# Attention and gate on one core: TensorE's order of work in rounds of two units, with both PV products at the end

## The diff under test

TensorE walks through the 12 units of a step two at a time. A round has the first score group of the second unit, a pair of maxima, the second group, the Q/K or V product, a pair of maxima, both score groups of the next round's first unit, a pair of maxima, and then PV of both units. ScalarE empties the bank of the Q/K or V product after the second exponential of a unit instead of after the first, and the bank of the transposed maxima one unit later.

```diff
-FILL = {0: ("qk", 0), 2: ("qk", 1), 4: ("qk", 2), 6: ("qk", 3), 7: ("neg",), 8: ("v", 0), 10: ("v", 1)}
+FILL = {0: ("qk", 0), 2: ("qk", 1), 4: ("qk", 2), 6: ("qk", 3), 8: ("v", 0), 10: ("v", 1)}
+NEG_FILL, NEG_EMPTY = 7, 9
...
-                for n in range(NU):
-                    todo = maxes_of(n, plan.near, plan.far)
-
-                    def scores(pair):
-                        if n < NU - 1:
-                            score_part(trip, u, n + 1, pair)
+                for n in range(0, NU, 2):
+                    todo = maxes_of(n, plan.near, plan.far) + maxes_of(n + 1, plan.near, plan.far)
+
+                    def scores(m, pair):
+                        if m < NU:
+                            score_part(trip, u, m, pair)
...
-                    scores(0)
-                    if n % 2:
-                        maxes()
+                    scores(n + 1, 0)
+                    maxes()
+                    scores(n + 1, 1)
                     fill(trip, u, n, plan, 0)
                     fill(trip, u, n, plan, 1)
-                    scores(1)
-                    if n % 2 == 0:
-                        maxes()
+                    maxes()
+                    scores(n + 2, 0)
+                    scores(n + 2, 1)
+                    maxes()
                     pv_part(trip, u, n)
-                    maxes()
-                    fill(trip, u, n, plan, 2)
+                    pv_part(trip, u, n + 1)
+                    fill(trip, u, n + 1, plan, 2)
...
-                        if pair == 0:
+                        if pair == 0 and n == NEG_EMPTY and plan.neg:
+                            neg_out(trip)
+                        if pair == 1:
                             empty(trip, u, n, plan)
```

More of the change, by code:

```diff
@@ L873, in fill @@
                     v_part(trip, (u // 2 + 1) % 2, 4 * (u % 2) + 2 * at[0], part, 2)
-                if what == "neg" and plan.neg and part == 2:
+                if n == NEG_FILL and plan.neg and part == 2:
                     neg_part(trip)
@@ L906, in step @@
                         in_row(1, 2)
-                    if last and u == 2 and n == HALF_U + 1:
+                    if last and u == 2 and n == HALF_U + 2:
                         on_all(1, 2)
@@ L1060, in empty @@
                     qk_out(trip, u + 3, at[0] * QUARTER, QUARTER)
-                if what == "neg" and plan.neg:
-                    neg_out(trip)
                 if what == "v" and plan.v:
```

## What the kernel has to compute

```python
xn = layernorm(x)
q, k, v = split(xn @ w_attn + b_attn)                  # 32 heads of 16
scores = q @ k.T / 16 + slope[head] * (key - query)    # keys up to the query only
attn = softmax(scores)
s = (attn @ v) @ w_proj + b_proj
g = silu(xn @ kernel + bias + lora(xn))                # two low-rank terms
out = x + s * g
```

## The kernel as it stood

| what | value |
|---|---|
| time, median of 3 runs | 750.01 us (748.48 to 750.8) |
| profiled execution's own time | 748.37 us |
| its span in the profile | 746.5 us |
| TensorE busy | 657.0 us, 88% |
| VectorE busy | 546.6 us, 73% |
| ScalarE busy | 434.2 us, 58% |
| reductions of the maxima on VectorE | 371.9 us, 576 of 686 ns |
| exponentials on ScalarE | 328.3 us, 384 of 897 ns |

### Its profile

The page is one execution under the profiler, slowest core; times in us unless marked ns, Lnnn a source line. Parts: engine busy times, 40 slices in busy tenths (PEclk is TensorE's granted clock), DMA queues, the critical chain, the costliest instruction groups (busy, mean ns, idle before and its releaser), DMA issues.

```text
span 746.5 us, 17556 instructions
## 1 busy us (share of the span) xinstructions
PE 657.0 (88%) x7385; PEld 328.2 (44%) x7385; DVE 546.6 (73%) x919; ACT 434.2 (58%) x582; POOL 118.5 (16%) x112
## 2 busy tenths in 40 slices
PE   2579999998999999999989999999999978783796
PEld 1256633334545455454545445454545424221243
DVE  6978066645767877778778787777878788775778
ACT  4662211117777867778686787768677666692000
POOL 2665000001010200102020010102000000032300
PEclk9799999999999999999999999999999999897699
DMA  9931311220111010110201111120110111265195
GB/s 280 285 102 43 84 58 43 103 84 23 46 31 54 24 54 33 51 47 31 67 9 54 39 46 46 31 68 11 53 37 34 54 70 48 74 122 134 41 355 206
DMA packets 48181, 57.43 MB, mean 77 GB/s; under 512 B 17504, under 2 KB 24360, under 8 KB 48104
## 3 DMA queue, kind: packets, MB, share of 16 engines
q1 hardware_dynamic: 45800, 52.12, 22.8%
q10 hardware_dynamic: 2304, 4.20, 1.5%
HBM read 29.09 MB, written 9.11 MB: 51 GB/s over the span
## 4 chain that ended last, share of the span: by engine, by line
PE 62%; DVE 16%; DMA 8%; SPq 7%; issue 4%; ACT 3%; ACTq 0%; DVEq 0%
PE accp L788 15%; PE fillp L727 10%; PE fillp L689 9%; PE stp L764 7%; DVE tops L1285 7%; PE stp L847 6%; PE fillp L704 6%; DMA sc<-inv_d 4%; PE fillp L738 2%; DMA bqk<-b_qk 2%; PE stp L850 2%; PE stp L772 2%; PE stp L827 1%; SPq L404 1%; DVE att L1409 1%
## 5 line engine op out<-in xcount | busy, mean ns | idle before, releaser
L1285 DVE TENSOR_REDUCE tops<-fillp 128x4 f32<-128x512 f32 x576 | 371.9, 686 | 145.2 <-PE fillp L727 101.5
L1077 ACT ACTIVATE probs<-stp,exp_scale 128x1024 f32<-128x1024 f32 (+3 forms) x384 | 328.3, 897 | 65.1 <-PE stp L772 44.4
L788 PE MATMUL accp<-probs,va 128*32 128x512 f32 (+3 forms) x1536 | 166.4, 505 | 5.5 <-DVE raw L1321 5.5
L764 PE MATMUL stp<-qks 53*128 53x512 f16 (+3 forms) x768 | 129.5, 333 | 15.9 <-ACT probs L1077 15.2
L727 PE MATMUL fillp<-qks 51*128 51x512 f16 (+3 forms) x832 | 120.6, 316 | 9.2 <-DVE tops L1285 8.4
L689 PE MATMUL fillp<-xs,wqks 128*128 128x256 f16 (+1 forms) x696 | 99.5, 295 | 5.3 <-POOL wqks L1469 5.3
L764 PEld LDWEIGHTS stp<-qks 53*128 53x128 f16 x768 | 37.9, 93 | 108.3 <-ACT probs L1077 55.0
L689 PEld LDWEIGHTS fillp<-xs,wqks 128*128 128x128 f16 x696 | 65.7, 101 | 32.1 <-issue 13.4
L727 PEld LDWEIGHTS fillp<-qks 51*128 51x128 f16 x832 | 42.4, 93 | 76.4 <-DVE tops L1285 63.7
L772 PE MATMUL stp<-maskb,identb 64*128 64x64 bf16 (+1 forms) x1024 | 64.5, 202 | 0.0
L981 ACT ACTIVATE qk<-fillp,bqk,qk_back 128x256 f32<-128x256 f32 (+1 forms) x58 | 34.0, 586 | 42.1 <-PE fillp L689 29.0
(11 more groups left out here) (140 smaller groups left out, 489.1 us busy)
## 6 DMA issues: line engine op xcount, KB each, us to landing
qks<-pieces SPq DMA_DIRECT2D x192, 64.0 KB
probs<-in_L_attn_hidden_states SPq DMA_DIRECT2D x5, 1024.0 KB, 10.4
g_d<-probs ACTq DMA_DIRECT2D x16, 256.0 KB, 2.0
att<-raw SPq DMA_DIRECT2D x32, 128.0 KB
sc<-inv_d SPq DMA_DIRECT2D x8, 512.0 KB
out<-probs SPq DMA_DIRECT2D x12, 256.0 KB, 3.5
wqk<-w_qk SPq DMA_DIRECT2D x8, 256.0 KB, 2.8
va<-g_d SPq DMA_DIRECT2D x2, 1024.0 KB, 18.6
```

Of the source, the lines that this page charges most:

```text
L764: m = pe.matmul(stp[pairs.n % 2][:, j, 0:w], k_of(u, j, ROWS_ALL, pair, kb * P, (kb + 1) * P), q_of(u, j, ROWS_ALL, pair, (c + 1) * CH - w ...
L788: m = pe.matmul(accp[VC * h:VC * (h + 1), CH - w:CH], va[b][:, kb, g * HG + h, :], probs[(exps.n // 2 - 1) % 3][:, h, 0:w], start=(kb == 0 ...
L1077: act.activation(buf[:, 2 * pair:2 * pair + 2, 0:w], stp[i % 2][:, :, 0:w], ACT.Exp, scale=exp_scale[:, 0:1]).then_inc(s_exp, 1)
L1285: dve.tensor_reduce(tops[:, at:at + CT], bank[:, :].rearrange("p (s n) -> p s n", n=P), AX.X, ALU.max)\
```

## Expected

TensorE sets the round's length. Costs of 0.7 us less savings of 0.2 and 0.25 us give +0.25 us a round over about 90 rounds, 15 to 22 us, less a few: 765 us, between 742 and 780; slower 0.68.

## On the chip

Run time went up by 3.3%.

The kernel takes 773.99 us (median of 4 runs, 770.92 to 775.81) against 749.71 us on the same chip: 1.0331 times as long, 95% interval 1.0293 to 1.0369. It is slower by 24 us.

The account below looks back on a forecast made before the run.

Parts of the forecast that it names:

- The main cause: Last pair of maxima waits for a PSUM bank from the middle pair, two score groups earlier: about 0.5 us a round lost.
- some 0.2 us a round: Copy of the PV accumulator and transposed maxima, whose bank ScalarE empties later, together add some 0.2 us a round.
- The saving: Bringing a round's two PV products together removes one PV entry and one exit on TensorE: about 0.2 us a round saved.
- The sum of a round: Costs of 0.7 us less savings of 0.2 and 0.25 us: +0.25 us a round, over about 90 rounds with maxima.
- up to 0.25 us of idle time of the old order: TensorE's idle time in each old round, about 2.75 us over some 11 rounds; up to 0.25 us a round goes.
- less a few us where there are no maxima: Where there are no maxima the new order saves a few us, taken off the estimated 15 to 22 us loss.
- before the change nothing waited: In the old order, 1.54 us lay between two pairs that must start 1.19 us apart, so no wait.

## Looking back

### Why the prediction was right on the total, and where a step of it missed

- **The main cause was foreseen and holds.** The new order leaves two score groups between the middle and the last pair of maxima of a round, but the ring of three PSUM banks makes the last pair wait for the middle pair's first reduction. The prediction put this wait at about 0.5 us a round. In six successive rounds TensorE idled 0.46, 0.44, 0.42, 0.25, 0.47 and 0.26 us there, 0.38 us on average; counted from where the pair could have started, the round with 0.42 us lost 0.57 us, so the size was about right. With that one reduction shortened by 260 ns in the 87 rounds with maxima (22.6 us in all; it reads half of its bank, so half of it is left out of the maxima) the new order took 1.0042 times the time of before instead of 1.0331, some 22 us less, while the same edit gave the old order 9 us. With the last pair moved between the two PV products, and nothing left out, the wait ahead of it was gone and the kernel took 761.8 us, 1.0186 times the time of before.
- **The smaller cost of the transposed maxima was foreseen, as part of "some 0.2 us a round".** TensorE waited 0.68 us a step for ScalarE to empty their bank. Emptying it one exponential earlier gave about 12 us back (1.0167 times the time of before), 0.14 us a round; the idle time in the trace was 9.5 us. With both edits the new order stood level with the old one under the same short reduction, 0.9861 against 0.9877.
- **The saving was sized right.** 0.2 us a round were forecast for leaving and entering PV once less; the places in the timeline give 0.23 us. The Trainium skill, page "TensorEngine Tiling (Array Packing)", section Tiling Modes, says that a change of tiling mode drains TensorE. The trace agrees: PV works on column tiles (`128*32`) and scores on row tiles (`53*128`), and two PV products in succession held their place for 1.85 us, against 0.99 us each and an entry of 0.1 us.
- **The sum of a round came out.** +0.25 us a round was forecast, and 19.7 us over the 87 rounds up to the maximum over the projection weights is +0.23 us. The sum also took off up to 0.25 us of idle time of the old order; that term was not measured by itself.
- **The step that failed: "less a few us where there are no maxima".** The prediction took the last steps for a gain, since the PV products are paired there too. They became 7.4 us longer, so of the 9 us between the forecast of 765 us and the measured 774 us most lies there. Without Q/K products and with few maxima TensorE waits for ScalarE's exponentials there, and it can have two score groups in store for it at most; while TensorE does two PV products ScalarE runs dry (it idled 2.88 us until the scores behind a pair of PV products that took 3.60 us). Putting only the last two steps back into the old order gave 8 us (1.0226 times the time of before), with ScalarE busy for 27.14 of 34 us instead of 20.35. How much of it is the order and how much the lower granted clock there (0.80 against 0.95) was not separated.
- **A reading that missed:** the prediction held that before the change nothing waited, from two pairs with a 512-wide PV of 0.99 us between them. Where the PV between the middle and the last pair was 128 wide (0.42 us) the last pair of the old order waited for the same reduction, 0.28 us in one such round, and the old order gained 9 us from the shorter reduction where 0 to 5 us were expected. So part of the 22 us is time that both orders lose to this reduction; the difference, about 13 us, is what the new spacing costs in comparison. With the 12 us of the transposed maxima that makes 25 us, against 24 us lost, each figure known to about 5 us. The saving of the paired PV products, the longer end and the remaining waits about cancel: with the two edits together the new order was level with the old one under the short reduction.

### What to carry to other kernels

When two matmul groups are brought together to save a change of tiling, look at what had stood between the groups around them: a PV of 1 us was the time in which VectorE freed a bank, and the 0.23 us saved in a round cost 0.38 us of idle time on average. Work out the distance between users of the same PSUM bank, from the start of one, over the reduction, to the start of the next (here 1.2 to 1.4 us), and compare it with the work that the order leaves in between. An engine with idle time (VectorE at 70%) can still be what everything waits for.

### What the runs showed of the hardware that was not expected

At the end the granted clock of TensorE was lower in the new order, 0.80 over 34 us against 0.95 with single PV products in the last two steps. Timeline of TensorE in the new order, after a wait for VectorE:

```profile
659.60 0.40 PE L728 MATMUL fillp<-qks 51*128 51x256 f16 x2 [3.42 <-DVE tops L1287]
...
661.91 3.60 PE L789 MATMUL accp<-probs,va 128*32 128x512 f32 x16
665.44 0.60 PE L765 MATMUL stp<-qks 53*128 53x512 f16 x4
...
668.11 0.39 PE L765 MATMUL stp<-qks 53*128 53x512 f16 x2 [0.53 <-ACT probs L1077]
...
668.51 3.47 PE L789 MATMUL accp<-probs,va 128*32 128x512 f32 x16
```

Two PV products that take 1.92 us elsewhere took 3.60 us after 3.42 us of idle time and, once more, 3.47 us after waits for ScalarE (1.06 and 0.53 us), near twice as long. Busy time and granted clock (third figure from the end; 1.00 is 2.4 GHz, and about 0.50 is the lower level, 1.2 GHz) of these two stretches:

```profile
662.00:665.00 3.00, 3.00 (x16) 0.51 (x16) 2.90 (x7) 1.06 (x2) 0.00 (x0) 0.50 0.00 0
...
668.60:671.80 3.20, 3.20 (x16) 0.50 (x16) 0.00 (x0) 1.46 (x2) 0.00 (x0) 0.52 0.00 0
```

ScalarE idled 2.88 us until the scores behind the first of these pairs, and TensorE then waited for its exponentials:

```profile
665.93 4.13 ACT L1077 ACTIVATE probs<-stp,exp_scale 128x1024 f32<-128x1024 f32 x4 [2.88 <-PE stp L765]
```

The old order had a similar wait (3.12 us) at that place, after which only two single PV products were slow:

```profile
639.32 1.93 PE L788 MATMUL accp<-probs,va 128*32 128x512 f32 x8 [3.12 <-DVE raw L1321]
...
642.79 1.94 PE L788 MATMUL accp<-probs,va 128*32 128x512 f32 x8
...
645.79 1.07 PE L788 MATMUL accp<-probs,va 128*32 128x512 f32 x8
```

The Trainium skill, page "TensorE: Matmul & The Clock Gate", section What's actually happening, describes two levels of the clock, of which activity releases the higher. Both levels appear in these rows. How much of the 7 us at the end is the clock and how much the idle ScalarE was not separated.
